# Making the next group's rows, entry norm and first projection inside the third stage of a two-group transformer pipeline

**Trace summary.** How to read it: one execution, slowest core, us unless ns; L and a number is a source line. 1 busy time by engine, 2 the same in 40 slices (tenths; PEclk the granted TensorE clock), 3 DMA queues, 4 the chain that set the end, 5 groups by cost and what they waited for, 6 DMA issues and landing times. The chain is left out here.

```text
span 5000.5 us, 55506 instructions
## 1 busy us (share of the span) xinstructions
PE 4101.9 (82%) x17410; PEld 2440.5 (49%) x17410; DVE 3000.7 (60%) x5750; ACT 2788.3 (56%) x6185; POOL 2053.4 (41%) x1328
## 2 busy tenths in 40 slices
PE   6887788888878888887987979879788888888846
PEld 3445454455545454454644545445454445445412
DVE  4326567556576574765657656666557647477464
ACT  4465457455575465664565646755557555565432
POOL 2113245444264351653436434444336435264334
PEclk9799999999989999998998989989899999999867
DMA  3020013011031111211121111301113111121212
GB/s 100 1 84 1 27 45 118 29 45 38 32 118 42 33 46 62 80 48 33 51 85 56 49 34 49 110 31 47 35 39 118 33 41 44 53 91 46 74 52 73
DMA packets 188862, 274.38 MB, mean 55 GB/s; under 512 B 23448, under 2 KB 102900, under 8 KB 188532
## 3 DMA queue, kind: packets, MB, share of 16 engines
q1 hardware_dynamic: 186340, 268.72, 16.8%
q10 hardware_dynamic: 2192, 1.70, 0.1%
HBM read 215.54 MB, written 54.79 MB: 54 GB/s over the span
## 5 line engine op out<-in xcount | busy, mean ns | idle before, releaser
L592 POOL TENSOR_TENSOR work<-work 128x512 f32<-128x512 f32 x512 | 671.4, 1314 | 1140.1 <-DVE work L652 1074.1
L1344 POOL TENSOR_TENSOR work<-work,minus_half 128x8 f32<-128x8 f32 x256 | 467.3, 1839 | 592.3 <-DVE work L1327 590.8
L560 PE MATMUL psum<-work,w_up 128*128 128x512 f32 x1024 | 557.5, 628 | 91.9 <-DVE work L652 87.1
L1446 ACT ACTIVATE work<-psum,work 128x128 f32<-128x128 f32 (+1 forms) x1024 | 391.7, 395 | 431.6 <-DVE work L1468 431.2
L652 DVE SCALAR_TENSOR_TENSOR work<-work,psum 128x512 f32<-128x512 f32 x528 | 361.4, 685 | 425.5 <-ACT work L584 424.5
L584 ACT ACTIVATE work<-psum 128x512 f32<-128x512 f32 x528 | 315.5, 598 | 466.4 <-PE psum L560 455.7
L566 PE MATMUL psum<-work,w_down 128*128 128x512 f32 x1024 | 536.6, 606 | 5.1 <-POOL work L592 5.1
L1411 PEld LDWEIGHTS psum<-work 128*128 128x128 f32 x3072 | 400.8, 202 | 60.9 <-issue 60.2
L1411 PE MATMUL psum<-work 128*128 128x64 f32 x3072 | 418.8, 282 | 4.1 <-DVE work L1478 4.1
L1275 PE MATMUL psum<-wqkv,xn 128*128 128x512 f32 x768 | 380.0, 622 | 35.0 <-DVE xn L1573 28.9
L902 DVE TENSOR_TENSOR_SCAN work<-work,psum 128x256 f32<-128x256 f32 x512 | 323.1, 673 | 73.2 <-issue 35.1
(11 more groups left out here) (210 smaller groups left out, 8682.7 us busy)
## 6 DMA issues: line engine op xcount, KB each, us to landing
work<-expert_weight_rows SPq DMA_DIRECT2D x1024, 128.0 KB, 2.9
position_scores<-work SPq DMA_DIRECT2D x64, 768.0 KB, 3.5
work<-position_scores SPq DMA_DIRECT2D x64, 512.0 KB, 3.8
work<-state_readout_rows SPq DMA_DIRECT2D x72, 256.0 KB, 4.3
rows<-state_readout_rows SPq DMA_DIRECT2D x32, 256.0 KB, 3.9
sq<-state_readout_rows SPq DMA_DIRECT2D x24, 256.0 KB, 4.2
rows<-in_L_attn_q SPq DMA_DIRECT2D x8, 256.0 KB, 3.4
expert_weight_rows<-work SPq DMA_DIRECT2D x16, 128.0 KB, 2.3
```

The lines of the kernel that those rows point to most:

```text
L560: nc.tensor.matmul(UP, b.w_up[:, p * 128:(p + 1) * 128], self.xn, start=True, stop=True).then_inc(self.up, 1)
L592: pool.tensor_tensor(h, h, self.weights[p % self.SLOTS], ALU.mult).then_inc(self.gated, 1)
L1344: pool.tensor_tensor(half, half, b.minus_half[:].broadcast_to([128, LH]), ALU.pow).then_inc(self.inv_norm, 1)
L1446: ins = self.nc.scalar.activation(out[:, x, -n:] if t else out[:, x], self.scores(m)[:, x], ACT.Exp, bias=self.neg_max[i % 2][:, slot:slot ...
```

**Timings so far.**

| what | value |
|---|---|
| median of 3 runs | 5003.36 us (4996.8 to 5006.51) |
| profiled execution: own time / span | 5002.3 us / 5000.5 us |
| PE busy | 4101.9 us (82%) |
| PEld busy | 2440.5 us (49%) |
| DVE busy | 3000.7 us (60%) |
| ACT busy | 2788.3 us (56%) |
| POOL busy | 2053.4 us (41%) |
| granted clock of PE, mean | 0.921 |

**Task.**

```python
x = L0_attn_q                                    # (16, 256, 128)
x = x + 0.5 * local_ffn(layernorm(x))            # first stage, early half
x = x + rel_pos_attention(layernorm(x))          # second stage, early half
x = x + 0.5 * local_ffn(layernorm(x))            # third stage, early half
x = x + 0.5 * experts(layernorm(x))              # first stage, late half
x = x + state_space(layernorm(x))                # second stage, late half
x = x + 0.5 * experts(layernorm(x))              # third stage, late half

def local_ffn(x):                                # the local transformer
    for l in range(2):
        q, k, v = split(shift_token(x) @ wqkv[l])      # projection
        q, k = rotary(l2norm(q) * qs[l]), rotary(l2norm(k) * ks[l])
        x = x + window_attention(q, k, v) @ wo[l]      # attention, 8 heads, window 64
        h = layernorm(shift_token(x)) * ln_g[l] + ln_b[l]
        a, g = split(h @ w1[l] + b1[l])
        x = x + (a * gelu(g)) @ w2[l] + b2[l]          # the mix
    return x

def experts(x):                                  # 64 experts, top 8, all computed
    w = normalised_sigmoid_of_top8(x @ centroids.T)
    return shared(x) + sum(w[:, e] * (silu(x @ W_up[e]) @ W_down[e]) for e in range(64))
```

**Change tried.** The loop is turned by one stage: its body is now second stage, third stage, first stage of the next group. `Ahead`, in the third stage, loads the rows of group g + 1, turns them and makes their entry norm in the third slot, and makes the projection of pass 0 in the sixth slot. `Carry`, in the first stage, moves the streams, turns and stores the finished rows, and the stage starts at the first attention, with no projection of pass 0 and no filler before it. The experts' steps are shared out anew over the slots: in the carried first stage their norm and routing stand in the first slot. After the norm of passes 1 and 3 a preload of the gelu table is put in. The very first group and the last group's late half are made as before.

```diff
+class Ahead:
+    def sync(self, sp):
+        sp.dma_start(self.b.rows[:], self.src[...]...).then_inc(self.rows_in, 16)
+    def entry_tensor(self, pe, now, r):
+        if r == 0:
+            pe.wait_ge(self.rows_in, 16)
+            pe.wait_ge(now.p_copied, 2 * now.GROUPS)
+            for t in range(TILES):
+                ins = nc.tensor.transpose(bank(b, 2)[:, t * 128:(t + 1) * 128], b.rows[:, t, :], b.ident[:])
+        elif r == 1:
+            pe.wait_ge(self.copied, 1)
+            pe.wait_ge(now.scaled, 4)
+            self.norm.tensor(pe, b.x_next[:], (3, 2), steps=(0,))
+        elif r == 2:
+            self.norm.tensor(pe, b.x_next[:], (3, 2), steps=(1,))
+        elif r == 7:
+            pe.wait_ge(self.norm.done, 1)
...
+    def shift(self, dve):
+        dve.wait_ge(self.norm.done, 1)
+        self.ffn.shift(dve, slice(0, SEQ), self.b.cent).then_inc(self.ffn.rows_shifted, 1)
+
+class Carry:
+    def tensor(self, pe):
+        if self.dst is not None:
+            for t in range(TILES):
+                ins = self.nc.tensor.transpose(bank(self.b, 7)[...], self.b.x_late[...], self.b.ident[:])
+            ins.then_inc(self.turned, 1)
+    def scalar(self, act):
+        if self.dst is not None:
+            act.wait_ge(self.turned, 1)
+        self.nc.scalar.copy(self.b.x_late[:], self.b.x[:]).then_inc(self.moved, 1)
+        self.nc.scalar.preload_act_table_set("natural_log_exp_and_others")
+    def vector(self, dve):
+            self.nc.vector.tensor_copy(self.b.rows[:], bank(self.b, 7)...).then_inc(self.copied, 1)
+    def gpsimd(self, pool):
+        pool.tensor_copy(b.y, b.cent).then_inc(self.carried, 1)
+        pool.wait_ge(self.moved, 1)
+        pool.tensor_copy(b.x[:], b.x_next[:]).then_inc(self.carried, 1)
+    def sync(self, sp):
+            sp.wait_ge(self.copied, 1)
+            sp.dma_start(self.dst[...]..., self.b.rows[:]).then_inc(self.rows_out, 16)
...
+            if i % 2 == 1:
+                s.preload_act_table_set("gelu_and_others")
...
-    def due(guests, r):
-        return (r + 1) * guests // LocalFfn.ROUNDS - r * guests // LocalFfn.ROUNDS
+    PLAIN, CARRIED, AHEAD = (5, 6, 7, 5, 6, 7), ({1: 1, 3: 1, 5: 1, 7: 1}, 8, 8, 6, 7, 9), (6, 7, 7, 6, 7, 4)
+    def due(self, slot, r):
+        shares = self.CARRIED if self.carry else self.AHEAD if self.ahead else self.PLAIN
...
             def _(pe):
-                for k in range(5):
-                    self.project_tensor(pe, 0, k)
-                    if k == 2:
-                        beside.tensor(pe, 2)
-                    if k >= 2:
-                        keep_busy(self.nc, self.b, 3, (8, 14, 0)[k - 2])
+                if carry:
+                    carry.tensor(pe)
+                else:
+                    for k in range(5):
...
                 for r in R:
                     project(pe, self.project_tensor, 2, r, self.PROJECT_AT)
                     project(pe, self.mix_tensor, 1, r, self.MIX_AT)
-                    beside.tensor(pe, due(7, r))
+                    if ahead:
+                        ahead.entry_tensor(pe, self, r)
+                    beside.tensor(pe, due(2, r))
...
                 for r in R:
+                    if ahead:
+                        project(pe, ahead.ffn.project_tensor, 0, r, self.PROJECT_AT)
                     project(pe, self.mix_tensor, 3, r, self.MIX_AT)
-                    beside.tensor(pe, due(7, r))
+                    beside.tensor(pe, due(5, r))
...
-        stages(0, True, False)
-        with nc.Fori(1, GROUPS) as g:
-            stages(g, True, True)
-        stages(GROUPS, False, True)
+        first_and_third(nc, b, sems, "first", ..., True, False, lambda beside: load_tokens(...), ...)
+        rest_of_weights(nc, b, sems.stage("rest"), later_loaded, len(later))
+        middle_and_third(0, True, False, True)
+        first(1, True, False)
+        with nc.Fori(1, GROUPS - 1) as g:
+            middle_and_third(g, True, True, True)
+            first(g + 1, True, True)
+        middle_and_third(GROUPS - 1, True, True, False)
+        store_tokens(nc, b, sems.stage("store"), dst, GROUPS - 2, True)
...
+        first_and_third(nc, b, sems, "first", A["weight_rows"], False, True)
+        middle_and_third(GROUPS, False, True, False)
+        store_tokens(nc, b, sems.stage("store"), dst, GROUPS - 1, False)
```

More of the change, by code:

```diff
@@ L87, in allocate @@
     b.x_late = sb("x_late", [128, TOK])
+    b.x_next = sb("x_next", [128, TOK])
     b.pair = sb("pair", [128, 2 * TOK])
@@ L128 @@
 WORK = 21920
+FFN_SPACE = 4160
 STAGED = 2 * 512 + 2 * AH * AD + DIM
@@ L657, in vector, with first_and_third @@
                                    op0=ALU.mult, op1=ALU.add).then_inc(self.done, 1)
-def first_and_third(nc, b, sems, name, weight_rows, early, late, load=None, transfers=([], None)):
+def first_and_third(nc, b, sems, name, weight_rows, early, late, load=None, transfers=([], None), carry=None, ahead=None):
     carve = Carve(b)
@@ L666, in first_and_third @@
     if early:
-        ffn_stage(nc, b, sems.stage(f"{name}_ffn"), beside, carve.at, transfers)
+        space = FFN_SPACE if carry or ahead or late else 0
+        assert carve.at <= space
+        ffn_stage(nc, b, sems.stage(f"{name}_ffn"), beside, space, transfers, carry and carry(sems.stage("carry")), ahead and ahead(sems.stage("ahead")))
     beside.rest(nc)
@@ L1206, in _, with ffn_stage @@
             norm.vector(dve, dst, (0, 1), steps=(1,))
-def ffn_stage(nc, b, stage_sem, beside, space, transfers):
+def ffn_stage(nc, b, stage_sem, beside, space, transfers, carry, ahead):
     prefixed = lambda prefix: (lambda name: stage_sem(f"{prefix}_{name}"))
-    norm_block(nc, b, prefixed("entry"), b.x[:], b.y[:], beside)
-    LocalFfn(nc, b, prefixed("passes"), space).run(beside, transfers)
+    if not carry:
+        norm_block(nc, b, prefixed("entry"), b.x[:], b.y[:], beside)
+    LocalFfn(nc, b, prefixed("passes"), space, carry, ahead).run(beside, transfers)
@@ new lines, with __init__, entry_scalar, entry_vector @@
+class Ahead:
+    def __init__(self, nc, b, sem, src, g):
+        self.nc, self.b, self.src, self.g = nc, b, src, g
+        self.rows_in, self.turned, self.copied = sem("next_rows_in"), sem("next_rows_turned"), sem("next_x_copied")
+        self.norm = Norm(nc, b, sem, (b.cent, b.cent))
+        self.ffn = LocalFfn(nc, b, lambda name: sem(f"passes_{name}"), FFN_SPACE)
+    def sync(self, sp):
+        sp.dma_start(self.b.rows[:], self.src[bass.ds(self.g * TOK, TOK), :].rearrange("(t p) d -> p t d", p=128)).then_inc(self.rows_in, 16)
+    def entry_tensor(self, pe, now, r):
+        nc, b = self.nc, self.b
+        if r == 0:
[12 more added lines that the diff above has]
+            pe.wait_ge(self.norm.done, 1)
+    def entry_scalar(self, act, r):
+        if r == 1:
+            self.norm.scalar(act, (3, 2), steps=(0,))
+        elif r == 3:
+            self.norm.scalar(act, (3, 2), steps=(1,))
+    def entry_vector(self, dve, r):
+        if r == 0:
+            dve.wait_ge(self.turned, 1)
+            self.nc.vector.tensor_copy(self.b.x_next[:], bank(self.b, 2)).then_inc(self.copied, 1)
+        elif r == 4:
+            self.norm.vector(dve, self.b.cent, (3, 2), steps=(1,))
+    def shift(self, dve):
+        dve.wait_ge(self.norm.done, 1)
+        self.ffn.shift(dve, slice(0, SEQ), self.b.cent).then_inc(self.ffn.rows_shifted, 1)
@@ L1224, with __init__ @@
     GROUPS = 6
-    def __init__(self, nc, b, sem, space):
+    def __init__(self, nc, b, sem, space, carry=None, ahead=None):
         self.nc, self.b = nc, b
+        self.carry, self.ahead = carry, ahead
+        self.first = 1 if carry else 0
         self.rows_shifted, self.projected, self.evicted = sem("rows_shifted"), sem("projected"), sem("projections_evicted")
@@ L1265, in project_tensor @@
         l, cols = self.where(i)
+        i -= self.first
         if k == 0:
@@ L1286, in project_scalar @@
         s, b = self.nc.scalar, self.b
+        odd = i % 2
+        i -= self.first
         raw, tile = self.raw, 2 * i
@@ L1339, in project_gpsimd @@
     def project_gpsimd(self, pool, i, t):
-        b, tile = self.b, 2 * i + t
+        b, tile = self.b, 2 * (i - self.first) + t
         lens, queries, sine = self.lens[t], self.cosine[t][:, 0:INNER], self.sine[t]
@@ L1359, in pair_scores @@
         if m == 0:
-            pe.wait_ge(self.evicted, 10 * (i + 1))
+            if i >= self.first:
+                pe.wait_ge(self.evicted, 10 * (i - self.first + 1))
             if i == 2:
@@ L1504, in mix_tensor @@
             if i % 2 == 0:
-                pe.wait_ge(self.evicted, 10 * (i + 2))
+                pe.wait_ge(self.evicted, 10 * (i - self.first + 2))
             else:
@@ L1584, in mix_vector @@
             dve.wait_ge(self.mixed, i + 1)
+            if self.carry and i == 0:
+                dve.wait_ge(self.carry.carried, 2)
             v.tensor_tensor(y, y, one[:, 0:SEQ], ALU.add).then_inc(self.y_ready, 1)
@@ L1612 @@
```

(139 more changed lines are left out.)

30 lines of the change are left out of this document (25 added, 5 removed).

**Outcome.** New time over old: 0.9722, so faster.

The changed kernel takes 4863.96 us (median of 4 runs, 4858.49 to 4871.84); the kernel before took 5004.93 us in the same comparison. The ratio is 0.9722 (95% interval 0.9710 to 0.9733), which is 141 us less. The profiled execution took 4871.84 us, its span is 4869.5 us, so the two profiled spans are 131 us apart; the profiled execution of the changed kernel is the slowest of its four.

What follows compares the result with a forecast made beforehand. The order of the work, one piece waiting for another, was taken to bound the turn. 44.6 - 8 - 18, about 19 us for each of seven turns, or 130 us, gave 4870 us, range 4810 to 4945 us at 8 in 10.

Steps and rivals of the forecast that it cites:

- What stays of the stretch: At the turn between groups: 8 us of 44.6 us stay, for a bare stage change, turning rows for the store, loop's turn.
- The projection in the sixth slot: Third stage, sixth slot: taking in pass 0's projection costs 9 us, from some 33 us (third slot) against 24 us (sixth).
- The entry norm in the third slot: Turning and entry norm of the next rows: some 3 us of matmuls, 4 us with their waits.
- The experts' norm and routing in the first stage: Now in the first slot: put at 5 us, its guests moving to other slots at the same cost as before.
- What is given back, in all: Costs returning in the slots, from projection, turning and entry norm, experts' norm and routing: 18 us a turn.
- PE near its limit in the slots: Slots on either side of the turn: PE nearly full, 21.3 of 24.1 us busy in the sixth, at full clock.
- The fillers: At the turn: 7.8 us of PE's 26.6 busy us are filler matmuls, which fall away.
- The way to a slower kernel: In-order queue waits lengthen several slots of both stages by 4 to 6 us each; near 5030 us; slower 0.07.

**Why the prediction was right.**

The main cause: between the third stage of one group and the first attention of the next stood a serial stretch, the store, load, entry norm and projection, that took 46.8 us a cycle with about 1.6 of four engines (PE, DVE, ACT, POOL) working on average. The change leaves 4.6 us of it and runs the same work, without the fillers, inside slots that already ran, where it costs less than it did alone. By the trace, a cycle (one pass of the loop) has 42.3 us less in the turn, 15.8 us more in the third stage, 3.6 us more in the first and 4.2 us more in the second; net 18.7 us less, and seven turns make 131 us, the difference of the two profiled spans; the medians differ by 141 us. 4870 us was predicted, 4864 us measured, and the mechanism is the one that was predicted. That the total came within 6 us is partly luck, since the errors of its terms cancel.

- *What stays of the stretch.* Predicted: 8 us of 44.6 us, for a stage change, the store's transposes and the loop's turn, so 36.6 us go. Measured: 42.3 us go from the turn and 4.2 us come back ahead of the second stage, where the loop now turns; 38.1 us. With the loop turned alone, nothing moved ahead, the kernel took 5000.5 us against 5005.6 us (ratio 0.9994, 0.9984 to 1.0003), the turn 3.6 us shorter and the second stage 4.2 us longer. So the new order of stages is worth nothing by itself.
- *The projection in the sixth slot.* Predicted at 9 us, from how much longer the third slot is, with a projection and a mix, than the sixth, with a mix. No line that the prediction cites shows the 33 us that it put for the third slot; from the end of one mix to the end of the next the trace has 32.0 us there and 23.2 us in the sixth, which is the same 9 us. This term was too small. The third stage grew by 15.8 us with norm and projection, and by 3.5 us when only the load of the rows, the norm and the store were moved, so projection and new shares of the experts cost 12.3 us there. From mix to mix the sixth slot grew by 8.7 us (23.2 to 31.9), as predicted, but with four of the experts' steps instead of seven; up to the last step of the experts it went from 25.9 to 33.0 us. Against the kernel with only rows, norm and store moved, the sixth slot is 7.3 us longer and the five others 5.0 us together; four of these five have one step of the experts more each, which the prediction had not priced in the third stage. No run changed the shares alone, so that these steps cost the 5.0 us is argued, not shown.
- *The entry norm in the third slot.* Predicted 4 us; with rows, norm and store moved but not the projection, the third slot is 4.3 us longer and the third stage 3.5 us.
- *The experts' norm and routing in the first stage.* Predicted 5 us; the six slots are 3.6 us longer.
- *What is given back, in all.* Predicted 18 us, measured 12.3 + 3.5 + 3.6 = 19.4 us. The low term (projection) and the high ones (norm, routing, what stays) cancel to within 1 us a turn, so the total is better than its parts.
- *PE near its limit in the slots*, as the prediction had it (21.3 of 24.1 us busy in the sixth). Only half right. In the sixth slot of the changed kernel PE is busy for 24.7 of 32.1 us, less than before in share. Of its 7.4 idle us 5.4 end with DVE, in two waits:

```profile
2243.39 1.98 PE L1380 MATMUL psum<-wqkv,xn 128*128 128x512 f32 x4 [2.11 <-DVE xn L1685]
...
2260.01 3.68 PE L1641 MATMUL psum<-sq,w 128*128 128x256 f32 x8 [3.31 <-DVE sq L1706]
```

  In the longer one, DVE's queue has the projection's rotary steps ahead of the mix's: ScalarE has the norm of the mix ready at 2257.32 us, and DVE takes it up at 2259.10 us, 1.8 us later, after steps of the projection.

- *What is cheaper in the slots.* Part of it is PE's own pace: at one turn of the kernel before five of the projection's twelve matmuls took 0.85 to 1.06 us, where in the sixth slot of the changed kernel, at a granted clock of 0.95, they take 0.59 us (one 0.70). That is about 2 us a turn. The rest is put down to work that runs beside other work, by elimination: the order of the stages, the fillers and the early table load brought no gain when each was changed alone.
- *Where the gain lies.* With only rows, norm and store moved, and the projection left at the head of the first stage, the kernel took 4929 us (ratio 0.9855, 0.9838 to 0.9873). That is 76 us of the gain; the other 65 us come with the projection, the routing and the new shares of the experts. Both pieces of the stretch pay.
- *The fillers.* The prediction counted 7.8 us of filler matmuls a turn among the work that falls away, but not in its sum. That was right: the kernel before without them took 5016.6 us, slower by 0.27% (0.17 to 0.37).
- *The way to a slower kernel*, waits in the in-order queues of 4 to 6 us in several slots of both stages, did not come. Only the third slot (4.9 us) and the sixth (7.1 us) of the third stage grew that much, the two that took work in and whose growth is counted above. No other slot grew by more than 2.5 us.
- *The early load of the gelu table*, not priced in the prediction: alone it moved nothing (ratio 0.9997, 0.9987 to 1.0007). The kernel changed without it took 4875 us, not separable from 4864 us.

**What to carry to other kernels.**

Where a loop's stages are each full but a serial stretch stands between them, count how many engines work at once in the stretch and in the slots beside it; where the first number is well below the second (here 1.6 against 2.1), the work of the stretch can be cheaper inside the slots, and the sum of what leaves minus what comes back can be read from slots that already hold the same mixture of work. Price the guests that must make room as well, since they lengthen the slots they go to. Turning the loop so that the next item's head lies in the last stage was free here, but brought nothing by itself.

**What the runs showed of the hardware.**

- Filler matmuls in PE's waits earned their place: without them the granted clock of a turn, a mean of its two levels of 1.2 and 2.4 GHz, was 0.61 instead of 0.75, and the kernel was 0.27% slower, though PE had 34 matmuls less to do there.
- DVE is stretched beside POOL. One line of POOL and two of DVE in the timeline of the changed kernel's sixth slot (start, duration):

```profile
2252.34 1.77 POOL L1454 TENSOR_TENSOR work<-work 128x512 f32<-128x512 f32 x1
...
2252.57 0.41 DVE L1420 TENSOR_TENSOR work<-work,rope_w 128x256 f32<-128x256 f32 x1
2252.90 1.49 DVE L1421 TENSOR_TENSOR work<-work,rope_w 128x256 f32<-128x256 f32 x1
```

  Two DVE operations of one form took 0.41 us, where POOL's had just begun, and 1.49 us, where it was under way (POOL's own spans are rough). Over the whole trace it is plain: of the 128 DVE operations of L1441 (two SBUF inputs, 128x512) the 58 beside no operation of POOL or only its small 128x8 one took 0.69 us, and 65 beside POOL's 128x512 ones took 1.42 to 1.65 us (the other five, at the very start of such a one, 0.69 us). The Trainium skill, "SBUF — State Buffer", section "Who interferes with whom", says that a DVE instruction with two SBUF inputs contends with a GpSimd instruction that reads SBUF; the trace agrees in kind, 1.42 to 1.65 against 0.69 us.
- A table load is 1.28 us, and the next activation follows at once (in the kernel before an Exp ends at 1697.27, the load starts at 1697.29 and the tanh behind it at 1698.58). The Trainium skill, "ScalarE: Activation LUTs", section "What ACT_TABLE_LOAD costs", gives about 1283 ns for the load, which agrees, and about 1380 ns of drain beside it, which these lines don't show: from the end of the Exp to the tanh it is 1.31 us.
- In the third slot of the changed kernel the early gelu load is wasted, since the entry norm of the next rows needs Ln and Exp right behind it; four loads stand within 8 us of ACT:

```profile
2154.37 1.28 ACT L1670 ACT_TABLE_LOAD   x1
2155.66 1.28 ACT L354 ACT_TABLE_LOAD   x1
2156.96 0.69 ACT L356 ACTIVATE pair<-psum,eps 128x512 f32<-128x512 f32 x1
2157.68 0.63 ACT L358 ACTIVATE pair<-pair 128x512 f32<-128x512 f32 x1
2158.32 1.28 ACT L586 ACT_TABLE_LOAD   x1
...
2160.23 1.28 ACT L1675 ACT_TABLE_LOAD   x1
```
